# A new order of steps in the attention, router and shared expert stage of a gated cross-attention and MoE block

## What was changed

The loops of TensorE, ScalarE, VectorE and GpSimd get a new order. The first batch's keys (squares, sum of squares, inverse norms, normalising) are split from its queries. GpSimd sets the constants; the two gates come with the constants instead of two DMAs; the contexts of batches 1 to 7 load from SyncE's queue; 16 matmuls on zeros run at TensorE's start.

```diff
@@ sync
-            sp.dma_start(xs[:, 0, :], x[0]).then_inc(s_in[0], 16)
+            sp.dma_start(xs[:, 0, :], x[0]).then_inc(s_x0, 16)
             for g, (b0, b1) in list(enumerate(GROUPS))[1:]:
                 sp.dma_start(xs[:, b0:b1, :], ...).then_inc(s_in[g], 16)
+                sp.dma_start(qc[:, b0:b1, 1, :], ctx_kv[b0:b1]...).then_inc(s_in[g], 16)
@@ tensor
-            pe.wait_ge(s_cst, 16)
-            sumsq(0)
-            sumsq(1)
-            pe.wait_ge(s_setup, 2)
-            for t in range(B):
-                scores(t, 0)
-                pv(t - 1, 0)
-                sumsq(t + 2)
-                pv(t - 1, 1)
-                scores(t, 1)
-                positions(t - LAG_POS)
-                turn_z(t - LAG_ATT)
-                pv(t - 1, 2)
-                logits(t - LAG_ATT)
-                pv(t - 1, 3)
-            for t in range(B, B + LAG_POS):
-                for step in range(4):
-                    pv(t - 1, step)
-                positions(t - LAG_POS)
-                turn_z(t - LAG_ATT)
-                if t == B:
-                    sh_gate_up(0)
-                if t == B + 2:
-                    sh_gate_up(1)
-                logits(t - LAG_ATT)
-            counts()
-            sh_down(0)
-            for q in range(2, B // 2):
-                sh_gate_up(q)
-                sh_down(q - 1)
+            def warm_up():
+                pe.wait_ge(s_warm, 1)
+                for _ in range(WARM):
+                    pe.matmul(bank[7][:, 0:T], warm[:, 0:P], warm[:, :], start=True, stop=True)
+            warm_up()
+            sumsq_first_keys()
+            for t in range(-3, 11):
+                positions(t - 3)
+                scores(t, 1)
+                pv(t - 1, 2)
+                pv(t - 1, 3)
+                turn_z(t - 2)
+                scores(t + 1, 0)
+                logits(t - 2)
+                if t == 8:
+                    sh_gate_up(0)
+                sumsq(t + 3)
+                if t == 9:
+                    sh_gate_up(1)
+                pv(t, 0)
+                pv(t, 1)
+                if t == 10:
+                    sh_down(0)
+            counts()
+            sh_gate_up(2)
+            sh_down(1)
+            sh_gate_up(3)
+            sh_down(2)
@@ sh_gate_up (tensor)
-                else:
-                    pe.wait_ge(s_h_s, q)
                 for k in range(2):
+                    if q >= 1:
+                        pe.wait_ge((s_sg_s, s_h_s)[k], q)
@@ scalar
-            act.dma_start(gates[:, 0:1], g_xattn.partition_broadcast(P)).then_inc(s_gate, 16)
-            act.dma_start(gates[:, 1:2], g_ffn.partition_broadcast(P)).then_inc(s_gate, 16)
-            for g, (b0, b1) in list(enumerate(GROUPS))[1:]:
-                act.dma_start(qc[:, b0:b1, 1, :], ctx_kv[b0:b1]...).then_inc(s_in[g], 16)
...
-            for t in range(B):
-                inv_den(t - LAG_ATT)
-                load_v(t - LAG_ATT + VRING)
-                exp_scores(t, 0)
-                exp_scores(t, 1)
-                rstd(t - LAG_ATT)
-                inv_norms(t + 2)
-                exp_logits(t - LAG_POS)
-                exp_scores(t, 2)
-                exp_scores(t, 3)
...
+            tanh_gates()
+            exp_table()
+            inv_norms_first_keys()
+            for t in range(-3, 10):
+                exp_scores(t, 2)
+                exp_scores(t, 3)
+                if t == 4:
+                    z_high(0)
+                inv_den(t - 1)
+                load_v(t + 1)
+                exp_scores(t + 1, 0)
+                if t == 9:
+                    sh_hidden_high(0)
+                exp_scores(t + 1, 1)
+                rstd(t - 1)
+                if t == 8:
+                    z_high(1)
+                exp_logits(t - 2)
+                if t == 8:
+                    sh_silu(0)
+                inv_norms(t + 3)
+            z_high(2)
+            sh_silu(1)
+            exp_table()
+            sh_hidden_high(1)
+            z_high(3)
+            sh_silu(2)
+            sh_hidden_high(2)
+            sh_silu(3)
+            sh_hidden_high(3)
@@ vector
-            dve.memset(blank[:, :, :], 0.0).then_inc(s_blank, 1)
...
+            for t in range(-4, 12):
+                if t == 2:
+                    ready_made()
+                six_rows(t - 4)
+                if t == -3:
+                    squares_first_keys()
+                inv_weight_sum(t - 4)
+                destinations(t - 4)
+                if t == 11:
+                    z_low(2)
+                weights(t - 4)
+                normalise(t + 1)
+                copy_zT(t - 3)
+                if t == 7:
+                    z_low(0)
+                att_over_den(t - 2)
+                if t == 11:
+                    sh_hidden(1)
+                add_residual(t - 2)
+                if t == 10:
+                    sh_hidden(0)
+                copy_logits(t - 3)
+                stats2(t - 2)
+                top_logits(t - 3)
+                mean_var2(t - 2)
...
+                ln1(t + 3)
+                six_of_eight(t - 3)
...
+                not_taken(t - 3)
+                chosen_experts(t - 3)
+                ln1_stats(t + 4)
+                ln2(t - 2)
+                chosen_rows(t - 3)
+                choices_before(t - 2)
+                squares(t + 3)
+                weight_sum(t - 3)
+                if t == -2:
+                    normalise_first_keys()
+            sh_hidden_low(1)
+            sh_base(0)
+            sh_base(1)
+            sh_hidden(2)
+            sh_hidden_low(2)
+            sh_hidden(3)
+            count_max()
+            sh_hidden_low(3)
+            sh_base(2)
@@ gpsimd
+            pool.memset(warm[:, :], 0.0).then_inc(s_warm, 1)
             pool.memset(minus_half, -0.5).then_inc(s_fills0, 1)
+            pool.memset(blank[:, :, :], 0.0).then_inc(s_blank, 1)
+            pool.memset(rows_bf[:, :], float(E)).then_inc(s_rows, 1)
...
-            for t in range(B + LAG_POS):
-                rstd(t + 4)
-                if t < 4:
-                    split_shared(t)
-                if live(t - LAG_POS):
-                    scatter(t - LAG_POS)
+            for t in range(1, 20):
+                rstd(t - 1)
+                if t == 9:
+                    split_shared(3)
+                if t == 7:
+                    split_shared(1)
+                scatter(t - 12)
+                if t == 7:
+                    split_shared(2)
+                if t == 5:
+                    split_shared(0)
+                if t == 3:
+                    tokens()
```

More of the change, by code:

```diff
@@ L34 @@
 BLANKS = 4
+WARM = 16
 RING = 6
@@ L43 @@
 GROUP_OF = [g for g, (b0, b1) in enumerate(GROUPS) for _ in range(b0, b1)]
-LAG_ATT, LAG_POS = 2, 3
 TWO_TILES = TILES * P * E + E - 1
@@ L50, with flamingo_block_kernel @@
 VRING = 4
-C_IDENT, C_BLOCK, C_TRI, C_IOTA, C_ONES_E, C_ONES_O, C_FLOOR, C_TOKEN, C_CAP, C_EPS, C_END = (
-    0, 128, 256, 384, 416, 448, 480, 481, 489, 491, 492)
-def flamingo_block_kernel(nc, x, ctx_kv, ctx_v, g_xattn, g_ffn, wg_router, w_gate, w_up, w_down,
+C_IDENT, C_BLOCK, C_TRI, C_IOTA, C_ONES_E, C_ONES_O, C_FLOOR, C_TOKEN, C_CAP, C_EPS, C_GATES, C_END = (
+    0, 128, 256, 384, 416, 448, 480, 481, 489, 491, 492, 494)
+def flamingo_block_kernel(nc, x, ctx_kv, ctx_v, wg_router, w_gate, w_up, w_down,
                           ws_gate, ws_up, ws_down, consts, out):
@@ L88, in flamingo_block_kernel @@
         rows_bf = sb("rows_bf", [P, P], BF16)
-        gates = sb("gates", [P, 2])
+        gates = cst[:, C_GATES:C_GATES + 2]
+        warm = sb("warm", [P, T], BF16)
         tg = sb("tg", [P, 2])
@@ L173, in flamingo_block_kernel @@
         num_ps, den_ps, ss_ps = bank[4][:, 0:T], bank[4][:, T:2 * T], bank[6]
+        ss_first = [bank[6][:, 0:T], bank[5][:, 0:T]]
         t_ps = bank[7][:, 0:T].rearrange("p (c n) -> p c n", c=KC)
@@ L179, in flamingo_block_kernel @@
         shared_y = [bank[6], bank[4]]
+        s_x0, s_c0 = sem("x_loaded0"), sem("ctx_loaded0")
         s_in = [sem(f"in_loaded{g}") for g in range(len(GROUPS))]
-        s_cst, s_gate, s_wr, s_wsh = sem("consts_loaded"), sem("gates_loaded"), sem("router_loaded"), sem("shared_loaded")
-        s_tg, s_setup, s_pconst = sem("tanh_gates"), sem("setup_dve"), sem("token_numbers")
+        s_cst, s_wr, s_wsh = sem("consts_loaded"), sem("router_loaded"), sem("shared_loaded")
+        s_tg, s_tri, s_pconst = sem("tanh_gates"), sem("tri_ready"), sem("token_numbers")
+        s_warm, s_m6fill, s_rows = sem("warm_ready"), sem("m6_filled"), sem("rows_ready")
         s_blank, s_toka = sem("blank_rows"), sem("add_tokens")
@@ L236, in arrived @@
         def arrived(eng, b):
-            eng.wait_ge(s_in[GROUP_OF[b]], 32)
+            if b:
+                eng.wait_ge(s_in[GROUP_OF[b]], 32)
+            else:
+                eng.wait_ge(s_x0, 16)
         def tokens_of(b):
@@ L292, in _ @@
```

(212 more changed lines are left out.)

2 lines of the change are left out of this document (removed).

## The program it belongs to

```python
# x, ctx: (8, 128, 256); 8 heads of 16 rows; attention runs over the last axis
q  = layernorm(x)                        # k = v = ctx
qn, kn = l2norm(q, per head), l2norm(ctx, per head)
att = softmax(5 * qn^T kn) applied to ctx          # per batch and head, 256 x 256
x  = x + tanh(g_xattn) * att
z  = layernorm(x).reshape(1024, 256)               # 1024 tokens
scores = softmax(z @ wg_router.T)                  # 32 experts
w, idx = top_k(scores, 6); w = w / (sum(w) + 1e-20)
pos = running count of the tokens of each expert   # capacity 384 rows each
y  = sum over 6 of w * (silu(xe @ w_gate) * (xe @ w_up)) @ w_down   # F = 176
sh = (silu(z @ ws_gate) * (z @ ws_up)) @ ws_down                    # FS = 352
out = x + tanh(g_ffn) * (y + sh)
```

## The kernel as it stood

| what | value |
|---|---|
| time, median of 3 runs | 284.2 us (283.15 to 285.0) |
| the profiled execution | 284.75 us, span 282.9 us |
| TensorE busy over the span | 234.2 us (83%) |
| VectorE, ScalarE, GpSimd busy | 196.7, 188.2, 164.8 us |
| TensorE busy from 45 to 55 us (attention) | 8.89 of 10 us |
| TensorE busy from 92 to 100 us (behind attention) | 1.71 of 8 us, granted clock 0.77 |
| all engines from 100 to 265 us | TensorE 159.72 of 165 us |
| DMA from 25 to 55 us | share 1.02, 419 GB/s |

### One profiled run, no edit

How to read it: one execution, slowest core, us unless ns; L and a number is a source line. 1 busy time by engine, 2 the same in 40 slices (tenths; PEclk the granted TensorE clock), 3 DMA queues, 4 the chain that set the end, 5 groups by cost and what they waited for, 6 DMA issues and landing times.

```text
span 282.9 us, 7034 instructions
## 1 busy us (share of the span) xinstructions
PE 234.2 (83%) x2090; PEld 196.6 (69%) x2090; DVE 196.7 (70%) x506; ACT 188.2 (67%) x418; POOL 164.8 (58%) x144
## 2 busy tenths in 40 slices
PE   0659988998979289969999999999999999998200
PEld 0224444445548189968999999999999999997100
DVE  2794665646463844458888898888888888886235
ACT  2476766777752563238888888888888888886100
POOL 1355414776777677001777777777778677686700
PEclk9997999999999879999999999999999999999655
DMA  5999999999479633712899999999999999855877
GB/s 169 370 406 421 421 417 421 413 396 386 170 234 351 250 133 125 243 58 65 204 277 257 263 281 253 275 273 255 275 272 271 258 275 274 158 65 63 191 218 261
DMA packets 59461, 73.34 MB, mean 259 GB/s; under 512 B 4816, under 2 KB 53808, under 8 KB 59440
## 3 DMA queue, kind: packets, MB, share of 16 engines
q1 hardware_dynamic: 45968, 54.72, 57.6%
q0 software_dynamic: 11520, 16.26, 28.0%
q10 hardware_dynamic: 1952, 2.10, 2.1%
HBM read 36.49 MB, written 36.57 MB: 258 GB/s over the span
## 4 chain that ended last, share of the span: by engine, by line
PE 72%; DVE 8%; DMA 6%; ACT 5%; issue 5%; POOL 1%; SPq 1%; POOLq 0%; ACTq 0%
PE score_ps L450 27%; PE bank L450 17%; PE bank L409 9%; PE score_ps L527 5%; PE bank L560 5%; PE score_ps L389 4%; PE bank L378 3%; DMA acc<-probs,tok_a 3%; DMA back<-acc 2%; ACT probs L647 2%; DVE norms L850 1%; PE bank L430 1%; SPq L361 1%; DMA front<-in_x_dram 1%; DVE att L858 1%
## 5 line engine op out<-in xcount | busy, mean ns | idle before, releaser
L1225 POOL DMA_INDIRECT acc<-probs,tok_a x64 | 99.8, 1560 | 55.3 <-ACT probs L780 40.4
L450 PE MATMUL score_ps<-parts 128*128 128x352 f32 x384 | 74.1, 329 | 0.3 <-issue 0.3
L450 PE MATMUL bank<-parts 88*128 88x256 f32 x384 | 61.0, 295 | 1.0 <-DVE parts L1103 1.0
L450 PEld LDWEIGHTS score_ps<-parts 128*128 128x128 f32 x384 | 60.6, 189 | 0.5 <-issue 0.5
L1194 POOL DMA_INDIRECT slot_rows<-back,dest x48 | 47.9, 998 | 20.8 <-issue 20.8
L450 PEld LDWEIGHTS bank<-parts 88*128 88x128 f32 x384 | 49.5, 190 | 1.6 <-issue 1.5
L647 ACT ACTIVATE probs<-score_ps 128x1024 f32<-128x1024 f32 x32 | 31.0, 1021 | 6.8 <-PE score_ps L389 6.8
L1078 DVE TENSOR_TENSOR parts<-wgu,parts 128x704 fp32r<-128x704 f32 x32 | 28.5, 892 | 7.3 <-ACT parts L742 6.8
L752 ACT ACTIVATE probs<-score_ps 128x176 f32<-128x176 f32 x64 | 20.3, 318 | 18.7 <-PE score_ps L450 18.7
L780 ACT ACTIVATE probs<-bank,front 128x256 f32<-128x256 f32 x64 | 30.3, 474 | 2.3 <-PE bank L450 2.3
L1103 DVE TENSOR_TENSOR parts<-bank,parts 88x256 fp32r<-88x256 f32 x64 | 26.6, 415 | 0.0
(11 more groups left out here) (97 smaller groups left out, 330.0 us busy)
## 6 DMA issues: line engine op xcount, KB each, us to landing
slot_rows<-wgu SPq DMA_DIRECT2D x3, 5120.0 KB, 34.0
front<-slot_rows SPq DMA_DIRECT2D x32, 320.0 KB, 4.7
wgu<-in_L_ffn_w_gate_dram SPq DMA_DIRECT2D x32, 176.0 KB
wgu<-in_L_ffn_w_up_dram SPq DMA_DIRECT2D x32, 176.0 KB
norms<-in_L_ffn_w_down_dram SPq DMA_DIRECT2D x32, 176.0 KB
acc<-wgu SPq DMA_DIRECT2D x3, 1152.0 KB, 39.4
back<-acc SPq DMA_DIRECT2D x8, 256.0 KB, 5.4
vm<-in_ctx_v_dram SPq DMA_DIRECT2D x4, 256.0 KB, 8.6
```

Source lines behind the costliest of these rows:

```text
L450: mm = pe.matmul(ps, x_part, w_part, start=first and i == 0, stop=last and i == 2)
L1225: pool.indirect_dma_start(out=acc_dram[a][:, :], out_offset=bass.IndirectOffsetOnAxis(ap=tok_a[:, r, t:t + 1], axis=0), in_=ysc[:, r, t, : ...
```

## Measured

Run time went down by 2.5%.

The kernel after takes 277.26 us (median of 4 runs, 276.32 to 278.87) against 284.27 us of the kernel before: ratio 0.9748, 95% interval 0.9705 to 0.9791, so 7.0 us (2.5%) faster. The profiled execution took 276.32 us with a span of 274.4 us; its TensorE is busy 236.6 us (86% of the span), GpSimd 168.0 us (61%).

The account below looks back on a forecast made before the run. GpSimd's scatters, held by the third clear, were taken to bound the experts' start, at about 112 us instead of 120.8, with the expert stage unchanged. 284.2 less about 9 gave 275 us, 270.5 to 280 in 8 of 10 cases.

Parts of the forecast that it names:

- Scatters and not TensorE would hold the new start: Before the experts: GpSimd's scatters of router rows end last, so experts begin at about 112 us instead of 120.8.
- The third clear can't land before about 60, so the third batch can't scatter earlier: Clear of slot rows, issued at 14.1, takes 45.9 us; third batch scatters from about 60, against 66.47 before.
- The last scatter ends near 106.5: GpSimd: 36 scatters of 1.29 us end near 106.5 us in place of 112.9; then 1.5 to issue, 4 to land.
- A lap of about 8.4 us at best, attention 3 to 4 us earlier: Attention on TensorE: 8.4 us a batch instead of 9.44, some 6 us overall; first scores 3 to 4 us earlier.
- TensorE's chain 12 to 15 us sooner: Attention and shared expert on TensorE could end 12 to 15 us sooner, by earlier start, better order and interleaving.
- The other side: Wrongly placed wait in the new order makes each batch 1 us longer, last rows late: about 288 us; slower 0.06.

## Afterwards

### Why the prediction was right, and where a term was off

The main cause of the measured 7.0 us: the experts start 6.9 us earlier (113.86 us against 120.89), and what sets that start has changed. Before, attention and the shared expert came last: the shared expert's last hidden product ended at 120.74, and TensorE went on without a wait. After, it ends at 104.95, and TensorE waits 8.60 us for slots; GpSimd's scatters come last, and they wait 3.88 us for the third clear of the slot table. Of the 15.8 us by which TensorE is through sooner, 8.6 are lost in its wait for slots.

Point by point:

- *Scatters and not TensorE would hold the new start.* Right, and shown by experiment: 6.29 us more work on TensorE ahead of the experts left the time at 277.69 us, and leaving out the third clear brought it to 272.84 us with TensorE's program unchanged. In the six profiled executions with the new order (the kernel after and five variants of it) the last scatter ended between 104.43 and 110.78 us, and the time was that end plus 167.2 to 168.3 us each time. With the loops put back to the order of before, the last scatter ended at 110.76 and the time was 171.3 us more than that, as TensorE was the later one.
- *The third clear can't land before about 60, so the third batch can't scatter earlier.* Right in mechanism: the clear landed at 61.2 and the scatter followed at 62.02. With twelve copies on ScalarE in front, the first scores came over 3 us later; that cost no time with the clear (277.62 us), and 4.35 us without it (277.19 against 272.84), part of it from a slow lap of attention.
- *The last scatter ends near 106.5.* Off, and this is the term that was mis-sized: it ended at 109.10. The clear's landing and the wait behind it made 2.0 us of that (62.02 instead of 60), the 36 scatters 0.6 us (47.1 us where 46.5 had been seen before). The loads of the slots took 4.8 us from the last scatter's end to the first turn, not 5.5. So the experts began at 113.86, not at 112, and the gain was 7.0 us, not 9.
- *A lap of about 8.4 us at best, attention 3 to 4 us earlier.* Both off, in opposite ways: the lap fell to 7.90 us, since TensorE became busy 10.00 of 10 us and a lap needs less of it than the 8.4 us of busy time before, and the first scores came 2 us earlier. Neither shows in the time, as the clear stood in front of the third batch and the scatters ran without a gap behind it.
- *TensorE's chain 12 to 15 us sooner.* A little more, 15.8 us. With the loops of the four engines put back to the order of before, behind the new beginning, the kernel took 282.17 us, with its lap at 9.43 us; so the new beginning alone gives about 2.4 us, and the new order on top of it about 4.7.
- *The other side*, a wrongly placed wait or a table load ahead of the last router step: it didn't happen. The last batch's row weights were written by 91.5 us and its first scatter started at 101.4, and no table load stands in the chain of waits.

The Trainium skill, "Perfetto Trace Analysis", section "Optimization Strategy", says that a kernel may have several regimes with different contended engines, and that interleaving these can help. The trace agrees as far as TensorE goes: the stretch of the shared expert fell from 34 us, with 27.71 busy, to 28 us, with 26.45 busy. Only 6.9 of the 15.8 us reached the start of the experts, for GpSimd's scatters, and not TensorE, were by then what that start waits for.

The change also moved the contexts' loads from ScalarE's to SyncE's queue. The DMA rate from 8 to 15 us was 368 GB/s before and 370 after, from 45 to 55 us 419 and 416, and the third clear landed at 60.0 before and 61.2 after. The Trainium skill, "DMA: Bandwidth & Descriptors", section "Issuing engines are not separate DMA queues", says that issuing from more engines saves only the issuing time, since all run on the same 16 DMA engines; the trace agrees in that the rate stayed.

Open: why the landing of the clear varies from run to run. In the four profiled executions with the new order and all three clears it landed at 59.0, 61.2, 61.4 and 62.7, and the third batch's first scatter came at 60.43, 62.02, 62.31 and 63.49.

### What to carry to other kernels

When two chains end within a few microseconds of each other, the one that ends earlier bounds any gain on the other: work out its new end, step by step, before the sum is made, and look for what stands in front of it (here a clear of a table, 46 to 48 us from issue to landing, that nobody waited for until attention got faster). An engine that is busy all the time after a change isn't thereby the one that sets the end; a few microseconds of empty work put on it, or taken from its rival, tell which it is. The next step here is to get the clear out of the way. Leaving it out gained 4.4 us, and in the trace its wait is 3.6 us of that. Behind it stand the 48 scatters.

### What the runs showed that I had not expected

- Each scatter costs GpSimd 1.28 us from one start to the next (0.97 us and 0.30 us to issue), for 128 rows: 48 of them are 61 us, and the spacing is the same at a DMA share of 1.02 (45 to 55 us) and of 0.49 (92 to 100 us). In the run without the third clear they ran from 41.38 to 104.43 with not one wait for data that came late.
- The 16 matmuls of warm-up ended at 4.70 us, and the first scores, at 11.14, still took 2.09 us (granted clock 0.51 from 8 to 15 us), against 1.72 us at 13.10 in the kernel before, which has no warm-up. TensorE had been idle for 1.27 and 1.84 us among the steps between. With 32 matmuls, ending at 7.29 us, the first scores took 1.15 us, and the total time was the same. What slowed the first scores isn't shown: without the third clear they took 2.09 us too, while the granted clock of that stretch reads 1.00.
- A wait for slots of 5.0 us or 8.6 us leaves TensorE at the lower clock alike: the first turn of slots took 1.09 us in both cases (granted clock 0.50, the level of 1.2 GHz, from 110 to 115 us of the kernel after), against 0.60 us in the kernel before, which had no such wait.
